# Flamingo layer, last stage: pairs of GELU outputs added by GpSimd ahead of TensorE's strip sums, low part ahead of the output combinations

## The chip, the cores and the metric

The kernel runs on one core of a Trainium2 chip. The metric is device time in microseconds (us) for one launch. The engines are TensorE (PE, with its weight loads as PEld), VectorE (DVE), ScalarE (ACT), GpSimd (POOL) and SyncE (SP), which issues the output's transfer here. Each runs its own queue in program order; they meet through semaphores.

## The reference, cut to what matters

The layer has four residual steps: cross attention, a routed expert layer, a second attention by delays, and a ternary feed-forward layer. The change lies in the last alone, on 16384 tokens of 256 features, with 1024 hidden features:

```python
h = jnp.einsum('btd,hd->bth', x, absmean(W_fc))
h = jax.nn.gelu(h, approximate=False)
h = layernorm(h, ln_w, ln_b)
return jnp.einsum('bth,dh->btd', h, absmean(W_proj))
...
x = x + jnp.tanh(g_ffn[1]) * _L1_ffn_ref(_layernorm(x, axis=-1), ...)
```

The input `x` is normalised over its 256 features, and the GELU outputs again over the 1024 hidden features. The second normalisation needs, per token, the sum of the GELU outputs and the sum of their squares.

## The kernel before, in words

The last stage is the function `ternary_ffn`. It works in 32 turns `q` of 512 tokens (`G`, four blocks of 128: `SC`), two turns to an iteration of a loop, and in eight chunks `f` of 128 hidden features each. Hidden features lie on the partitions, tokens along a row of 512. Each engine has its own function with a loop over the turns and the eight steps; this order, written out by hand, is what decides what stands behind what.

- TensorE: `hidden(q, p, f)` (L1788) multiplies a chunk, four matmuls of 512 columns, since the input is held as a high and a low bf16 part. `back(q, p, f)` (L1800) multiplies the finished chunk by the second weights, eight matmuls of 256 columns, three steps later (`LAG`). `half_sum(q, r)` (L1814) adds half of the chunks over the partitions: rows of ones times the f32 GELU outputs (`hf`) and their squares (`hq`), in four strips of 32 rows that add up in one bank, eight matmuls. In the trace each of these f32 matmuls has two records, so a half sum has sixteen. `sums` (L1821) adds the strips, and `turn(q, c)` (L1777) transposes the next turn's normalised input.
- ScalarE: per chunk the GELU (L1861), a scaled copy to bf16, the high part (L1865), and the square (L1867). `high` (L1853) copies a transposed input to bf16, `sum_out` (L1873) takes the strip sums out of their bank.
- VectorE: `chunk(q, f)` (L1969) makes the low part of a chunk out of `hf` and the high part. `stats` (L1946, L1952) and `normalise` (L1959) prepare the next turn's input, `low_part` (L1965) its low bf16 part. `moments` (L1974 to L1980) makes mean and variance of the hidden features, `add` (L1984, L1986) the factors, and `add_rows` the output combinations: L1995 reads PSUM, L1999 reads two tensors in SBUF.
- GpSimd: `deviation(q + 1)` (L1893, L1897) and `deviation2(q - 1)` (L1902, L1906) make the reciprocal deviations of the input and of the hidden features; `finish(q - 1)` (L1911) adds a constant row to the four output blocks, which SyncE then stores.

A turn's sums and output are finished in the turn after it: its last three `back` calls, its second half sum and its output combinations are done between the steps of the next turn.

Of the kernel before, what the change touches and what calls it, by code (L numbers as in the profile page):

```python
# [11 lines left out]
ALU = mybir.AluOpType  # L12
# [1710 lines left out]
def ternary_ffn(nc, ctx, K):  # L1723
# [15 lines left out]
    def sem(name):  # L1739
        return new_signal(nc, K, "h_" + name)  # L1740
# [14 lines left out]
    osb = sb("osb", [P, SC, D])  # L1755
    tbank, sbank, hb, yb = banks[0], banks[1], banks[2:4], banks[4:8]
    (bns, mvs, ves, rss, xhs, tmm, th, tl, hmm, hfs, hqs, hh, hl, used, halves, s12s, sum_mm, m12s, msqs, vars_,
     ve2s, rs2s, cas, cbs, o1, o2, o3, stored, shares) = (sem(x) for x in (
        "bn", "mv", "ve", "rs", "xhat", "t_mm", "t_high", "t_low", "h_mm", "h", "h_square", "h_high", "h_low",
        "h_used", "h_half_summed", "h_sums", "sum_mm", "means", "mean_square", "variance", "ve2", "rs2",  # L1760
        "ca", "cb", "out1", "out2", "out3", "stored", "share"))
    outv = K.out.rearrange("(q s) p d -> q p s d", s=SC)

    def y_of(p, s):
# [3 lines left out]
    with nc.Block() as block:  # L1768

        @block.tensor  # L1770
        def _(pe):
            def turn(q, c):
                pe.wait_ge(xhs, q + 1)
                if c or not first(q, 1):
                    pe.wait_ge(tl, DC * q + c)
                for s in range(SC):
                    mm = pe.transpose(tbank[:, s * P:(s + 1) * P], xh[:, s, c * P:(c + 1) * P], K.ident[:, :])  # L1777
                mm.then_inc(tmm, 1)

            def hidden(q, p, f):  # L1780
                if f == 0:
                    pe.wait_ge(tl, DC * (q + 1))
                if f >= 2 or not first(q, 1):
                    pe.wait_ge(hfs, q * FC + f - 1)
                k = 0
                for part in range(2):
                    for c in range(DC):
                        mm = pe.matmul(hb[f % 2][:, :], wf[:, c, f * P:(f + 1) * P], xT[:, p, part, c, :],  # L1788
                                       start=k == 0, stop=k == 3)
                        k += 1  # L1790
                mm.then_inc(hmm, 1)

            def back(q, p, f):
                pe.wait_ge(hl, q * FC + f + 1)
                if f == 0 and not first(q, 2):
                    pe.wait_ge(o1, SC * (q - 1))

                for s in range(SC):
                    for part in range(2):
                        mm = pe.matmul(y_of(p, s), hT[:, f % RH, part, s * P:(s + 1) * P], wp[:, f, :],  # L1800
                                       start=f == 0 and part == 0 and s % 2 == 0,
                                       stop=f == FC - 1 and part == 1 and s % 2 == 1)
                mm.then_inc(used, 1)

            def half_sum(q, r):

                pe.wait_ge(hqs, q * FC + (r + 1) * HALF)
                if r == 0 and not first(q, 1):
                    pe.wait_ge(m12s, q)
                for i in range(0, HALF, 2):  # L1810
                    for k, src in enumerate((hf, hq)):
                        for j in range(2):
                            at = 64 * k + 32 * j
                            mm = pe.matmul(sbank[at:at + 32, :], K.ones[:, 0:32], src[:, r * HALF + i + j, :],  # L1814
                                           start=r == 0 and i == 0, stop=r == 1 and i == HALF - 2)
                mm.then_inc(halves, 1)

            def sums(q, p):
                pe.wait_ge(s12s, q + 1)
                for s in range(SC):  # L1820
                    mm = pe.matmul(sbank[:, 2 * s:2 * s + 2], s12[:, s * P:(s + 1) * P], share[:, :], start=True, stop=True)  # L1821
                mm.then_inc(sum_mm, 1)

            pe.wait_ge(shares, 3)
            turn(0, 0)
            turn(0, 1)
            for q, p, h in steps(pe, nq):
                for f in range(FC):
                    hidden(q, p, f)
                    if f >= LAG:  # L1830
                        back(q, p, f - LAG)
                    elif not first(q, 1):
                        back(q - 1, 1 - p, f + FC - LAG)
                    if f == 1 and not first(q, 1):
                        half_sum(q - 1, 1)
                    if f == 3 and not first(q, 1):
                        sums(q - 1, 1 - p)
                    if f == 5:
                        half_sum(q, 0)
                    if f in (4, 6) and not last(q, nq, 1):  # L1840
                        turn(q + 1, (f - 4) // 2)
            for f in range(FC - LAG, FC):
                back(nq - 1, 1, f)
            half_sum(nq - 1, 1)
            sums(nq - 1, 1)

        @block.scalar
        def _(act):
            def high(q, p, c):
                act.wait_ge(tmm, DC * q + c + 1)  # L1850
                if c == 0 and not first(q, 2):
                    act.wait_ge(hmm, (q - 1) * FC)
                act.activation(xT[:, p, 0, c, :], tbank[:, :], ACT.Copy).then_inc(th, 1)  # L1853

            def chunk(q, f):
                act.wait_ge(hmm, q * FC + f + 1)
                if not first(q, 1):
                    act.wait_ge(hl, (q - 1) * FC + f + 1)
                    if f % HALF == 0:
                        act.wait_ge(halves, 2 * (q - 1) + f // HALF + 1)  # L1860
                act.activation(hf[:, f, :], hb[f % 2][:, :], ACT.Gelu).then_inc(hfs, 1)  # L1861
                act.wait_ge(hfs, q * FC + f + 1)
                if f >= RH or not first(q, 1):
                    act.wait_ge(used, q * FC + f - RH + 1)
                act.activation(hT[:, f % RH, 0, :], hf[:, f, :], ACT.Copy, scale=lnw[:, f:f + 1]  # L1865
                               ).then_inc(hh, 1)
                act.activation(hq[:, f, :], hf[:, f, :], ACT.Square).then_inc(hqs, 1)  # L1867

            def sum_out(q):
                act.wait_ge(halves, 2 * q + 2)  # L1870
                if not first(q, 1):
                    act.wait_ge(sum_mm, q)
                act.activation(s12[:, :], sbank[:, :], ACT.Copy).then_inc(s12s, 1)  # L1873

            high(0, 0, 0)
            high(0, 0, 1)
            for q, p, h in steps(act, nq):
                for f in range(FC):
                    if f in (5, 7) and not last(q, nq, 1):
                        high(q + 1, 1 - p, (f - 5) // 2)  # L1880
                    chunk(q, f)
                    if f == 1 and not first(q, 1):
                        sum_out(q - 1)
            sum_out(nq - 1)

        @block.gpsimd
        def _(pool):
# [11 lines left out]
            def deviation2(q):  # L1899
# [5 lines left out]
                    pool.wait_ge(cas, q)  # L1905
                pool.tensor_tensor(rs2[:, :], ve2[:, :], half4, ALU.pow).then_inc(rs2s, 1)  # L1906

            def finish(q):
                for s in range(SC):
                    pool.wait_ge(o2, SC * q + s + 1)  # L1910
                    pool.tensor_tensor(osb[:, s, :], osb[:, s, :], gu2[:, :], ALU.add).then_inc(o3, 1)  # L1911
# [7 lines left out]
            for q, p, h in steps(pool, nq):  # L1919
                if not last(q, nq, 1):  # L1920
                    deviation(q + 1)
                for f in (3, 7):
                    if f == 3 and not first(q, 1):
                        deviation2(q - 1)
                    if f == 7 and not first(q, 1):
                        finish(q - 1)
            deviation2(nq - 1)
            finish(nq - 1)

# [9 lines left out]
        def _(dve):  # L1939
# [65 lines left out]
            low_part(0, 0, 1)  # L2005
            for q, p, h in steps(dve, nq):
                for f in range(FC):
                    if f == 1 and not last(q, nq, 1):
                        stats(q + 1)
                    if f == 3 and not last(q, nq, 1):  # L2010
                        normalise(q + 1)
                    if f == 4 and not first(q, 1):
                        moments(q - 1)
                    if f == 5 and not first(q, 1):
                        add(q - 1)
                        add_rows(q - 1, 1 - p, (0, 1))
                    if f == 7 and not first(q, 1):
                        add_rows(q - 1, 1 - p, (2, 3))
                    if f in (5, 7) and not last(q, nq, 1):
                        low_part(q + 1, 1 - p, (f - 5) // 2)  # L2020
                    chunk(q, f)
            moments(nq - 1)
            add(nq - 1)
# [107 lines left out]
```

## Time and profile before

| what | value |
|---|---|
| median of 3 runs | 4107.33 us (4104.44 to 4110.76) |
| the profiled execution | 4104.81 us |
| its span, first to last instruction | 4103.2 us |
| its mean granted TensorE clock | 0.962 of full speed |
| PE busy over the whole span | 3694.9 us (90%) |
| DVE busy | 2530.6 us (62%) |
| ACT busy | 2314.1 us (56%) |
| POOL busy | 1705.1 us (42%) |

The shares are means over eight stages with different limits. The last stage takes the last 700 us of the span, and its steady turns begin some 40 us into it. A row such as `PE h_bank L1788 <- DVE h_xT L1965: 47.1, 31, 1.7` in the view of waits says who waited, at which line, for whom, for how long in total, how many times, and the longest.

### The profile page before, as it was taken

How to read it: one execution, taken by the hardware profiler on the slowest of the kernel's cores; microseconds unless marked ns; L12 is line 12 of the kernel's file. 1: busy time of each engine (PE TensorE's matmuls, PEld its weight loads, DVE VectorE, ACT ScalarE, POOL GpSimd, SP SyncE). 2: the span in 40 equal slices, each digit the busy share in tenths (PEclk: the TensorE clock that was granted, in tenths of full speed). 3: DMA queues.
4: the chain of work that ended last, by engine and by line, in shares of the span. 5: the costliest groups of instructions: out<-in, count | busy, mean ns of one | idle time of the engine just before them, and what ended most of it. 6: DMA issues, size and time to landing. Idle time of an engine off the chain costs nothing. (4 is left out here: it accounts for less than half of the span.)

```text
span 4103.2 us, 90936 instructions
## 1 busy us (share of the span) xinstructions
PE 3694.9 (90%) x25376; PEld 2508.4 (61%) x25556; DVE 2530.6 (62%) x6213; ACT 2314.1 (56%) x7623; POOL 1705.1 (42%) x2108
## 2 busy tenths in 40 slices
PE   7999999999999999710999999998899798999998
PEld 4666666666666666410666666665566695555554
DVE  5888888888888888730333333333777335666665
ACT  4777777777777777445222222222454236777776
POOL 3555555555555555366011111100677631333333
PEclk9999999999999999855999999999999899999999
DMA  1111111111111111033111111111333351000000
GB/s 51 37 36 38 38 38 38 38 38 38 37 36 37 38 38 38 11 119 106 67 67 66 66 66 66 56 46 42 99 107 105 101 150 31 26 26 26 20 26 31
DMA packets 177818, 219.88 MB, mean 54 GB/s; under 512 B 25321, under 2 KB 144876, under 8 KB 177772
## 3 DMA queue, kind: packets, MB, share of 16 engines
q1 hardware_dynamic: 155916, 150.11, 12.0%
q0 software_dynamic: 16096, 48.25, 3.9%
q10 hardware_dynamic: 5760, 20.97, 1.3%
q8 instruction: 21, 0.34, 0.0%
q14 instruction: 25, 0.20, 0.0%
HBM read 143.62 MB, written 75.63 MB: 53 GB/s over the span
## 5 line engine op out<-in xcount | busy, mean ns | idle before, releaser
L525 ACT ACTIVATE a_pr<-a_bank,a_negm 128x128 f32<-128x128 f32 x2048 | 734.4, 393 | 334.5 <-PE a_bank L433 328.0
L344 POOL TENSOR_TENSOR a_km<-a_kT,a_headmask 128x1024 f32<-128x1024 f32 x256 | 596.4, 2351 | 201.8 <-DVE a_kT L645 201.8
L425 PE MATMUL a_bank<-a_km,a_qT 128*128 128x512 f32 x1024 | 578.9, 647 | 0.0
L1218 DVE SCALAR_TENSOR_TENSOR d_hT<-d_hb,d_hT 128x512 bf16<-128x512 f32 x320 | 219.0, 691 | 552.2 <-ACT d_hT L1188 552.2
L1188 ACT ACTIVATE d_hT<-d_hb 128x512 bf16<-128x512 f32 x320 | 190.4, 597 | 557.7 <-PE d_hb L1139 556.3
L1139 PE MATMUL d_hb<-d_tT,d_w 128*128 128x512 bf16 x1820 | 446.7, 380 | 39.9 <-DVE d_hT L1218 31.6
L525 ACT ACTIVATION_READ_ACCUMULATOR a_pr<-a_bank,a_negm 128x1 f32 x2048 | 475.6, 232 | 0.0
L1151 PE MATMUL d_yb<-d_w,d_hT 128*128 128x256 bf16 x3840 | 458.4, 273 | 0.0
L631 DVE TENSOR_REDUCE a_negm<-a_bank 128x4 f32<-128x512 f32 x512 | 351.9, 687 | 164.8 <-PE a_bank L425 84.2
L1151 PEld LDWEIGHTS d_yb<-d_w,d_hT 128*128 128x128 bf16 x3840 | 375.7, 98 | 94.7
L636 DVE TENSOR_TENSOR a_pT<-a_bank,a_pT 128x512 bf16<-128x512 f32 x512 | 350.6, 685 | 8.7 <-ACT a_pT L549 1.3
L1969 DVE SCALAR_TENSOR_TENSOR h_hT<-h_hf,h_lnw,h_hT 128x512 bf16<-128x512 f32 x256 | 192.5, 752 | 226.4 <-ACT h_hT L1865 226.4
L549 ACT ACTIVATE a_pT<-a_bank 128x512 bf16<-128x512 f32 x512 | 328.5, 642 | 0.4 <-PE a_bank L433 0.4
L433 PE MATMUL a_bank<-ident,a_pr 128*128 128x128 f32 x2048 | 325.4, 282 | 0.0
L1139 PEld LDWEIGHTS d_hb<-d_tT,d_w 128*128 128x128 bf16 x1920 | 184.9, 98 | 220.8 <-DVE d_hT L1218 51.2
L1788 PE MATMUL h_bank<-h_xT,h_wf 128*128 128x512 bf16 x945 | 249.6, 381 | 55.7 <-DVE h_xT L1965 48.9
L1112 POOL CAST d_w<-d_staging 128x2048 bf16<-128x2048 f32 x14 | 26.4, 1885 | 602.3 <-PE d_yb L1151 559.7
L1800 PE MATMUL h_bank<-h_wp,h_hT 128*128 128x256 bf16 x2048 | 265.1, 273 | 0.6 <-DVE h_hT L1969 0.6
L1800 PEld LDWEIGHTS h_bank<-h_wp,h_hT 128*128 128x128 bf16 x2048 | 200.3, 98 | 78.0 <-DVE h_hT L1969 0.9
L1356 POOL DMA_INDIRECT e_eo<-eout,e_at x128 | 128.3, 1002 | 269.0 <-DVE e_at L1443 234.0
L351 POOL TENSOR_SCALAR a_ve<-a_mv 128x1 f32<-128x1 f32 x128 | 24.5, 192 | 515.7 <-DVE a_mv L683 515.7
L1861 ACT ACTIVATE h_hf<-h_bank 128x512 f32<-128x512 f32 x256 | 150.8, 589 | 130.2 <-PE h_bank L1788 117.5
(272 smaller groups left out, 7980.5 us busy)
## 6 DMA issues: line engine op xcount, KB each, us to landing
d_rows<-disp SPq DMA_DIRECT2D x41, 512.0 KB, 3.2
disp<-a_zeros SPq DMA_DIRECT2D x128, 160.0 KB
eout<-d_ys ACTq DMA_DIRECT2D x40, 512.0 KB, 2.6
a_xin<-x SPq DMA_DIRECT2D x128, 128.0 KB
a_cin<-ctx SPq DMA_DIRECT2D x128, 128.0 KB
e_cin<-ctx SPq DMA_DIRECT2D x128, 128.0 KB
g_cin<-ctx SPq DMA_DIRECT2D x128, 128.0 KB, 2.3
out<-h_osb SPq DMA_DIRECT2D x32, 512.0 KB, 2.9
```

The costliest lines, as they stand in the source:

```text
L344: pool.tensor_tensor(km[:, p, c * HC:(c + 1) * HC, :], kT[:, c, :].unsqueeze(1).broadcast_to([P, HC, P]), headmask[:, :, :], ALU.mult).the ...
L425: pe.matmul(sbank[u % 2][:, :], qT[:, p, c, :], km[:, p, u * UNIT:(u + 1) * UNIT, :], start=False, stop=True).then_inc(smm, 1)
L433: mm = pe.transpose(tbank[u % 2][:, j * P:(j + 1) * P], pr[:, u % 2, j, :], K.ident[:, :])
L525: ex = act.activation(pr[:, u % 2, j, :], sbank[u % 2][:, j * P:(j + 1) * P], ACT.Exp, bias=negm[:, u % 2, j:j + 1], accum_out=den[:, p, u ...
L549: act.activation(pT[:, u % 2, 0, :, :].rearrange("p a k -> p (a k)"), tbank[u % 2][:, :], ACT.Copy).then_inc(pTa, 1)
L631: dve.tensor_reduce(negm[:, u % 2, :], sbank[u % 2][:, :].rearrange("p (a k) -> p a k", k=P), AX.X, ALU.max, negate=True).then_inc(negs, 1)
L636: dve.tensor_tensor(pT[:, u % 2, 1, :, :].rearrange("p a k -> p (a k)"), tbank[u % 2][:, :], pT[:, u % 2, 0, :, :].rearrange("p a k -> p ( ...
L1139: mm = pe.matmul(bank[:, 0:G], w1[:, ep, wp, c * FF + f * P:c * FF + (f + 1) * P], tT[:, tp, c, :], start=k == 0, stop=k == 5)
L1151: mm = pe.matmul(yb[s][:, 0:D], hT[:, f % RING, hp, s * P:(s + 1) * P], w2[:, ep, wp, f * D:(f + 1) * D], start=f == 0 and hp == 0 and wp ...
L1218: dve.scalar_tensor_tensor(hT[:, f % RING, 1, :], hb[f % 2][:, 0:G], 0.0, hT[:, f % RING, 0, :], ALU.max, ALU.subtract).then_inc(hl, 1)
L1788: mm = pe.matmul(hb[f % 2][:, :], wf[:, c, f * P:(f + 1) * P], xT[:, p, part, c, :], start=k == 0, stop=k == 3)
L1800: mm = pe.matmul(y_of(p, s), hT[:, f % RH, part, s * P:(s + 1) * P], wp[:, f, :], start=f == 0 and part == 0 and s % 2 == 0, stop=f == FC ...
```

## The change

GpSimd gets two new functions. `pair_squares(q, i)` adds the squares of chunk 2i+1 into those of chunk 2i, in place; `pair_rows(q, i)` does it for the GELU outputs themselves, after VectorE has read both chunks (semaphore `hl`). Four of each are done in a turn. TensorE's half sum waits for those sums (`hps`, `qps`) instead of the squares, and has four matmuls instead of eight. To give the sums time, the second half sum of a turn stands in step 2 instead of 1, the first in step 6 instead of 5, the sums in step 4 instead of 3, and the transposes in steps 3 and 5 instead of 4 and 6. VectorE's statistics and its normalising stand one step earlier, its moments and factors one step later, and the two low parts are in steps 4 and 6, there ahead of the output combinations.

```diff
@@ -1804,15 +1804,15 @@
 
             def half_sum(q, r):
 
-                pe.wait_ge(hqs, q * FC + (r + 1) * HALF)
+                pe.wait_ge(hps, q * HALF + 2 * r + 2)
+                pe.wait_ge(qps, q * HALF + 2 * r + 2)
                 if r == 0 and not first(q, 1):
                     pe.wait_ge(m12s, q)
-                for i in range(0, HALF, 2):
-                    for k, src in enumerate((hf, hq)):
-                        for j in range(2):
-                            at = 64 * k + 32 * j
-                            mm = pe.matmul(sbank[at:at + 32, :], K.ones[:, 0:32], src[:, r * HALF + i + j, :],
-                                           start=r == 0 and i == 0, stop=r == 1 and i == HALF - 2)
+                for k, src in enumerate((hf, hq)):
+                    for j in range(2):
+                        at = 64 * k + 32 * j
+                        mm = pe.matmul(sbank[at:at + 32, :], K.ones[:, 0:32], src[:, 4 * r + 2 * j, :],
+                                       start=r == 0, stop=r == 1)
                 mm.then_inc(halves, 1)
 
             def sums(q, p):
@@ -1831,14 +1831,14 @@
                         back(q, p, f - LAG)
                     elif not first(q, 1):
                         back(q - 1, 1 - p, f + FC - LAG)
-                    if f == 1 and not first(q, 1):
+                    if f == 2 and not first(q, 1):
                         half_sum(q - 1, 1)
-                    if f == 3 and not first(q, 1):
+                    if f == 4 and not first(q, 1):
                         sums(q - 1, 1 - p)
-                    if f == 5:
+                    if f == 6:
                         half_sum(q, 0)
-                    if f in (4, 6) and not last(q, nq, 1):
-                        turn(q + 1, (f - 4) // 2)
+                    if f in (3, 5) and not last(q, nq, 1):
+                        turn(q + 1, (f - 3) // 2)
             for f in range(FC - LAG, FC):
                 back(nq - 1, 1, f)
             half_sum(nq - 1, 1)
@@ -1876,10 +1876,10 @@
             high(0, 0, 1)
             for q, p, h in steps(act, nq):
                 for f in range(FC):
-                    if f in (5, 7) and not last(q, nq, 1):
-                        high(q + 1, 1 - p, (f - 5) // 2)
+                    if f in (4, 6) and not last(q, nq, 1):
+                        high(q + 1, 1 - p, (f - 4) // 2)
                     chunk(q, f)
-                    if f == 1 and not first(q, 1):
+                    if f == 2 and not first(q, 1):
                         sum_out(q - 1)
             sum_out(nq - 1)
 
@@ -1904,6 +1904,14 @@
                 if not first(q, 1):
                     pool.wait_ge(cas, q)
                 pool.tensor_tensor(rs2[:, :], ve2[:, :], half4, ALU.pow).then_inc(rs2s, 1)
+
+            def pair_squares(q, i):
+                pool.wait_ge(hqs, q * FC + 2 * i + 2)
+                pool.tensor_tensor(hq[:, 2 * i, :], hq[:, 2 * i, :], hq[:, 2 * i + 1, :], ALU.add).then_inc(qps, 1)
+
+            def pair_rows(q, i):
+                pool.wait_ge(hl, q * FC + 2 * i + 2)
+                pool.tensor_tensor(hf[:, 2 * i, :], hf[:, 2 * i, :], hf[:, 2 * i + 1, :], ALU.add).then_inc(hps, 1)
 
             def finish(q):
                 for s in range(SC):
@@ -1919,11 +1927,18 @@
             for q, p, h in steps(pool, nq):
                 if not last(q, nq, 1):
                     deviation(q + 1)
-                for f in (3, 7):
-                    if f == 3 and not first(q, 1):
-                        deviation2(q - 1)
-                    if f == 7 and not first(q, 1):
-                        finish(q - 1)
+                pair_squares(q, 0)
+                pair_rows(q, 0)
+                if not first(q, 1):
+                    deviation2(q - 1)
+                pair_squares(q, 1)
+                pair_rows(q, 1)
+                pair_squares(q, 2)
+                pair_rows(q, 2)
+                pair_squares(q, 3)
+                pair_rows(q, 3)
+                if not first(q, 1):
+                    finish(q - 1)
             deviation2(nq - 1)
             finish(nq - 1)
 
@@ -2005,19 +2020,19 @@
             low_part(0, 0, 1)
             for q, p, h in steps(dve, nq):
                 for f in range(FC):
-                    if f == 1 and not last(q, nq, 1):
+                    if f == 0 and not last(q, nq, 1):
                         stats(q + 1)
-                    if f == 3 and not last(q, nq, 1):
+                    if f == 2 and not last(q, nq, 1):
                         normalise(q + 1)
-                    if f == 4 and not first(q, 1):
+                    if f in (4, 6) and not last(q, nq, 1):
+                        low_part(q + 1, 1 - p, (f - 4) // 2)
+                    if f == 5 and not first(q, 1):
                         moments(q - 1)
-                    if f == 5 and not first(q, 1):
+                    if f == 6 and not first(q, 1):
                         add(q - 1)
                         add_rows(q - 1, 1 - p, (0, 1))
                     if f == 7 and not first(q, 1):
                         add_rows(q - 1, 1 - p, (2, 3))
-                    if f in (5, 7) and not last(q, nq, 1):
-                        low_part(q + 1, 1 - p, (f - 5) // 2)
                     chunk(q, f)
             moments(nq - 1)
             add(nq - 1)
```

The semaphores `hps` and `qps` are new. In the pieces of order below, of GpSimd and of VectorE, the lines of the kernel after are its own: L1910 is `pair_squares`, L1914 `pair_rows` and L1919 `finish` (L1911 before).

GpSimd's queue in one whole turn, from `deviation(q + 1)` to `finish(q - 1)`, before:

```order
L1893 TENSOR_SCALAR h_ve<-h_mv 128x4
L1897 TENSOR_TENSOR h_rs<-h_ve,half 128x4
L1902 TENSOR_SCALAR h_ve<-h_var 128x4
L1906 TENSOR_TENSOR h_rs<-h_ve,half 128x4
L1911 TENSOR_TENSOR h_osb<-h_osb,h_gu 128x256 x4
```

After, from the same `deviation(q + 1)` on, in the same turn:

```order
L1893 TENSOR_SCALAR h_ve<-h_mv 128x4
L1897 TENSOR_TENSOR h_rs<-h_ve,half 128x4
L1910 TENSOR_TENSOR h_hq<-h_hq 128x512
L1914 TENSOR_TENSOR h_hf<-h_hf 128x512
L1902 TENSOR_SCALAR h_ve<-h_var 128x4
L1906 TENSOR_TENSOR h_rs<-h_ve,half 128x4
L1910 TENSOR_TENSOR h_hq<-h_hq 128x512
L1914 TENSOR_TENSOR h_hf<-h_hf 128x512
```

Two more pairs follow, and only then the four output adds L1919, with the next turn's L1893 behind them: eight adds have come between one turn's first deviation and the next one's, six of them behind the second deviation (L1902, L1906).

VectorE's queue around the factors (`add`) and the first two rows of `add_rows`, in the same turn, before:

```order
L1984 TENSOR_SCALAR h_ca<-h_rs,gates 128x4
L1986 SCALAR_TENSOR_TENSOR h_cb<-h_ca,h_m 128x4
L1995 SCALAR_TENSOR_TENSOR h_osb<-h_bank,h_ca,xres 128x256 x2
L1999 SCALAR_TENSOR_TENSOR h_osb<-h_u,h_cb,h_osb 128x256 x2
L1965 TENSOR_TENSOR h_xT<-h_bank,h_xT 128x512
```

After, at the same place (L1980 is the low part, L1984 the chunk, L1999 and L2001 the factors, L2010 and L2014 the output combinations):

```order
L1980 TENSOR_TENSOR h_xT<-h_bank,h_xT 128x512
L1999 TENSOR_SCALAR h_ca<-h_rs,gates 128x4
L2001 SCALAR_TENSOR_TENSOR h_cb<-h_ca,h_m 128x4
L2010 SCALAR_TENSOR_TENSOR h_osb<-h_bank,h_ca,xres 128x256 x2
L2014 SCALAR_TENSOR_TENSOR h_osb<-h_u,h_cb,h_osb 128x256 x2
L1984 SCALAR_TENSOR_TENSOR h_hT<-h_hf,h_lnw,h_hT 128x512
```

The low part has moved from behind the combinations to ahead of the factors.

## Rows read from the trace of the kernel before

**Rows 1.** Stretch 3600 to 3700: us; each engine's busy us (instructions); granted clock, DMA, GB/s
```profile
3600.00:3700.00 100.00, 92.05 (x676) 55.65 (x692) 64.77 (x168) 75.33 (x129) 32.80 (x39) 1.00 0.08 26
```

**Rows 2.** Chain that ended last, one turn: start us, us, what
```profile
3705.49 0.61 DVE h_xT L1965
3706.10 0.36 issue
3706.46 0.81 PE h_bank L1788 x3
3707.27 0.87 PE h_bank L1800 x8
3708.14 0.86 PE h_bank L1788 x4
...
3709.88 1.85 PE h_bank L1814 x16
...
3715.31 0.79 PE h_bank L1821 x8
...
3717.86 0.44 PE h_bank L1777 x4
```

**Rows 3.** Waits of TensorE, last stage: total us, times, longest
```profile
PE h_bank L1788 <- DVE h_xT L1965: 47.1, 31, 1.7
```

**Rows 4.** Timeline, one chunk's way: start us, us, instruction [idle before it]
```profile
3707.49 0.60 ACT L1861 ACTIVATE h_hf<-h_bank 128x512 f32<-128x512 f32 x1 [1.59 <-PE h_bank L1788]
3708.20 0.72 ACT L1865 ACTIVATE h_hT<-h_hf,h_lnw 128x512 bf16<-128x512 f32 x1
3708.82 0.62 ACT L1867 ACTIVATE h_hq<-h_hf 128x512 f32<-128x512 f32 x1
3708.95 0.75 DVE L1969 SCALAR_TENSOR_TENSOR h_hT<-h_hf,h_lnw,h_hT 128x512 bf16<-128x512 f32 x1 [2.20 <-ACT h_hT L1865]
```

**Rows 5.** Timeline of VectorE and GpSimd: statistics, normalising, moments, deviation, combination
```profile
3709.62 1.40 DVE L1946 BATCH_NORM_STATS2 h_st<-xres 128x6 f32 x4
...
3714.95 1.38 DVE L1959 TENSOR_SCALAR h_xh<-xres,h_mv,h_rs 128x256 f32 x4
...
3716.91 0.15 DVE L1974 TENSOR_SCALAR h_m<-h_bank 128x8 f32<-128x8 f32 x1
...
3717.66 0.19 POOL L1902 TENSOR_SCALAR h_ve<-h_var 128x4 f32<-128x4 f32 x1 [4.41 <-DVE h_var L1980]
...
3718.01 1.01 POOL L1906 TENSOR_TENSOR h_rs<-h_ve,half 128x4 f32<-128x4 f32 x1 [0.16 <-POOL h_ve L1902]
...
3719.21 0.22 DVE L1984 TENSOR_SCALAR h_ca<-h_rs,gates 128x4 f32<-128x4 f32 x1
...
3719.97 0.88 DVE L1995 SCALAR_TENSOR_TENSOR h_osb<-h_bank,h_ca,xres 128x256 f32<-128x256 f32 x2 [0.34 <-DVE h_cb L1986]
...
4076.29 0.19 POOL L1902 TENSOR_SCALAR h_ve<-h_var 128x4 f32<-128x4 f32 x1 [9.88 <-DVE h_var L1980]
```

**Rows 6.** Single lines: duration ns min/median/max, first and last start
```profile
L344 POOL TENSOR_TENSOR a_km<-a_kT,a_headmask x256: 2340/2351/2363, 34.1 to 1690.2; 128x1024 f32<-128x1024 f32 x128
L1911 POOL TENSOR_TENSOR h_osb<-h_osb,h_gu x128: 717/908/1302, 3446.3 to 4098.4; 128x256 f32<-128x256 f32 x128
L1969 DVE SCALAR_TENSOR_TENSOR h_hT<-h_hf,h_lnw,h_hT x256: 718/751/1217, 3417.5 to 4085.1; 128x512 bf16<-128x512 f32 x128
L1893 POOL TENSOR_SCALAR h_ve<-h_mv x32: 201/531/533, 3406.2 to 4049.2; 128x4 f32<-128x4 f32 x32
```

**Rows 7.** Timeline, the last turn, where GpSimd's adds meet VectorE
```profile
4079.94 2.04 POOL L1911 TENSOR_TENSOR h_osb<-h_osb,h_gu 128x256 f32<-128x256 f32 x2 [2.35 <-DVE h_osb L1999]
4080.17 1.22 DVE L1969 SCALAR_TENSOR_TENSOR h_hT<-h_hf,h_lnw,h_hT 128x512 bf16<-128x512 f32 x1
...
4095.79 3.30 POOL L1911 TENSOR_TENSOR h_osb<-h_osb,h_gu 128x256 f32<-128x256 f32 x4 [2.69 <-DVE h_osb L1999]
```

**Rows 8.** Timeline of TensorE around 3205
```profile
3203.34 0.28 PE L1403 MATMUL e_bank<-e_brow,e_dc 3*128 3x257 bf16 x1
3207.27 0.80 PE L1552 MATMUL f_bank<-f_idft,spec 128*128 128x128 f32 x2 [3.65 <-DMA f_idft<-idft]
```

**Rows 9.** Stretch 3207 to 3227, columns as in Rows 1
```profile
3207.00:3227.00 20.00, 7.15 (x18) 5.10 (x18) 4.66 (x20) 0.40 (x1) 0.00 (x0) 0.51 0.15 40
```

More of the change, by code:

```diff
@@ L1757, in ternary_ffn @@
     (bns, mvs, ves, rss, xhs, tmm, th, tl, hmm, hfs, hqs, hh, hl, used, halves, s12s, sum_mm, m12s, msqs, vars_,
-     ve2s, rs2s, cas, cbs, o1, o2, o3, stored, shares) = (sem(x) for x in (
+     ve2s, rs2s, cas, cbs, o1, o2, o3, stored, shares, hps, qps) = (sem(x) for x in (
         "bn", "mv", "ve", "rs", "xhat", "t_mm", "t_high", "t_low", "h_mm", "h", "h_square", "h_high", "h_low",
         "h_used", "h_half_summed", "h_sums", "sum_mm", "means", "mean_square", "variance", "ve2", "rs2",
-        "ca", "cb", "out1", "out2", "out3", "stored", "share"))
+        "ca", "cb", "out1", "out2", "out3", "stored", "share", "h_paired", "square_paired"))
     outv = K.out.rearrange("(q s) p d -> q p s d", s=SC)
```

## Prediction, before the change was run

> **What bounds the kernel now.** I read the stretches first, then the chain, then the waits, then single rows of one turn. Only the last stage changes. In its steady part TensorE is busy 92 of 100 us, ScalarE 75, VectorE 65, GpSimd 33, at granted clock 1.00 [rows 1]. One turn (512 tokens) takes 21.10 us: the deviation op L1902 stands at 3717.66 and, 17 turns later, at 4076.29 [rows 5]. The chain of a turn is almost all TensorE: hidden 0.86 and back 0.87 per chunk, eight of each, 1.85 for each of two half sums, 0.79 for the sums, 0.44 for each of two transposes [rows 2]. It leaves TensorE once, where `hidden(q, 0)` waits for VectorE's low part, which stands behind the output combinations: 47.1 us in 31 turns, 1.52 each [rows 3].
>
> **What is removed.** (1) Half of the strip sums. A half sum goes from 16 records to 8, so 1.85 becomes about 0.93: 2 x 0.92 = 1.84 us a turn of TensorE. (2) The second low part moves ahead of the output combinations, in VectorE's step 6, so the 1.52 us wait should go. If TensorE stayed the bound, a turn would take 21.10 - 1.84 - 1.52 = 17.74 us. ScalarE's 75 of 100 us says that it could nearly follow (0.75 x 21.1 = 15.8).
>
> **What is added: eight GpSimd adds of 128x512 a turn.** No row shows that size. The nearest are the 128x256 add L1911, at least 0.717, and the 128x1024 product L344, 2.351 at the median [rows 6]; on the line between them 512 elements take 0.717 + 1.634/3 = 1.26 us. Eight are 10.1 us. GpSimd's old ops are four output adds (2.9) and two deviations (about 1.4 each), so 15.7 us alone, inside 21.1. The upper bound of an add is that of the line's steeper reading, in proportion to L1911's 0.717 (1.43); the lower, half of L344 (1.18). I take 1.26, since both ends are two-input f32 ops.
> The Trainium skill (GPSIMD Reference, section 3.1) gives 4497 ns for a 2048-element f32 add, so an estimate by proportion is 1.12 us; six of the eight stand on the loop below, and by that figure it would be 0.8 us a turn shorter, some 4152 us. Its section 4.1 advises VectorE for elementwise adds, at twice the speed; this change does the opposite.
>
> **The adds also exclude VectorE's ops with two SBUF inputs.** At 4080.17 a VectorE chunk took 1.22 instead of 0.75 [rows 6, 7]. The first of the GpSimd pair begun at 4079.94 ended near 4080.85 (median 0.91), the chunk 0.54 later at 4081.39, and the second GpSimd op 0.59 after that, at 4081.98. So they take turns. A blocked chunk needs 0.54 after release, a blocked 256-element output combination half, 0.27; a blocked GpSimd add 0.59 for 256 and, with 256 more at 2.13 ns, 1.13 for 512. VectorE has eight chunks and four such combinations a turn: 8 x 1.13 + 4 x 0.59 + 8 x 0.54 + 4 x 0.27 = 16.8 us of turns at the port. It fits, but only if GpSimd never waits.
>
> **It does wait, since its order is fixed.** In a turn its queue is: deviation(q+1), pair 0, deviation2(q-1), pairs 1 to 3, finish(q-1) (a pair is a sum of squares and a sum of rows). deviation2 waits for VectorE's moments in step 5, so pairs 1 to 3 are held behind it although their data are there; and the next turn's deviation stands behind pair 3 and four output adds, while VectorE waits for it in step 2 and has all later chunks queued behind that wait. I follow this loop, with zero at the end of VectorE's chunk 4.
> - Moments and deviation2: from L1974 at 3716.91 to the end of L1906 at 3719.02 [rows 5], so GpSimd is free at 2.1. TensorE's hidden 5 stands one hidden, one back and the sums behind hidden 4, which started 3.24 before zero (below), so at -0.7; chunk 5 ends 3.24 later and holds the port until 2.5.
> - Pair 1: 2.5 + 1.13 + 1.13 = 4.8. TensorE is ready for `half_sum(q, 0)` at 3.2 (two hidden, two back and a transpose from -0.7), waits for it, starts at 5.0, and hidden 7 starts at 5.95. Its GELU starts 1.03 later, the scaled copy 0.71 after that, and the square ends 1.24 behind the copy's start [rows 4]: 8.9. That releases the last squares' sum.
> - The port meanwhile: squares 2 to 5.9, combination 6.2, rows 2 to 7.3, combination 7.6, chunk 6 to 8.3, two PSUM combinations (0.88 [rows 5]) to 9.1, then squares 3 (1.13), a combination blocked (0.27), one unblocked (about 0.5) and chunk 7 (about 0.7): 11.7. Rows 3 end at 13.0.
> - finish(q-1): four adds and VectorE's chunks 0 and 1 in turn, 4 x 0.59 + 2 x 0.54 + 0.1 = 3.6 (four beside output combinations took 3.30 [rows 7]): 16.6.
> - deviation(q+2): 0.20 (the shortest L1893 [rows 6]) + 0.16 + 1.02 gives 18.0; VectorE starts 0.19 later (3719.21 behind 3719.02) and normalises for 1.38: 19.6 [rows 5].
> - TensorE, idle since about 16, starts the transpose 0.25 later (my estimate for a semaphore and a weight load, under the 0.36 us that stand behind a low part in the chain [rows 2]), 0.44; hidden 4 starts at 20.3. From hidden's start to the chunk's end it is 3.24 (3706.46 to 3708.95 + 0.75 [rows 2, 4]): **23.6 us**.
> So the loop is 2.5 us a turn longer than 21.10. TensorE's 3.36 us are hidden under it: gone as work, come back as waiting at the half sum (1.8) and above all at the transpose (3.9). VectorE's stats (1.40 [rows 5]) lie in the same shadow. The deviation was hidden before, since GpSimd stood waiting for it.
>
> **Sum.** The loop closes fully between turns 1 and 30, 29 times: 29 x 2.5 = 72.5. The interval after turn 0 has no output work and that ahead of turn 31 no deviation; there the shorter TensorE work shows, by my estimate -1.5 and -1.8. In the tail a last pair of adds (1.3) stands against the shorter half sum (-0.9), about 0. Together +69 on the profiled execution's 4104.8, so 4174; the median of the runs is 2.5 above it, so **4176 us**.
>
> **Rivals.**
> (A) TensorE stays the bound, because GpSimd's queue slips out of the loop (its adds are quicker than the line, or the port takes less). 31 x (17.74 - 21.10) = -104: 4003 us. For it speaks GpSimd's low share of 33 in 100. Against it: even with no exclusion at all the loop is long. Without it pair 1's two adds follow straight on and end at 2.1 + 2 x 1.26 = 4.6 and square 7 at 8.6 at the latest; squares 3 and rows 3 then end at 11.1, finish at 14.0, deviation at 15.4, and the rest is 5.5: 20.9. That is (B).
> (B) The exclusion costs next to nothing: loop 20.9, 29 x -0.2 - 3.3 = -9, 4098 us, the edge of no difference. Against it stand the rows of the tail, where the two engines met and both were late.
> (C) The clock falls as well. My walk leaves TensorE idle for 3.9 us a turn. At 3203.62 it stood 3.65 us, and the granted clock of 3207 to 3227 was 0.51, the lower level of 1.2 GHz, though longer gaps follow in that stretch [rows 8, 9]; the gaps of 1.67 us in the present turns leave it at 1.00. If every turn paid the transpose and hidden 4 again, 0.44 + 0.86 = 1.3, that is 29 x 1.3 = 38: 4214 us. Which turns would pay I can't tell.
> (D) The change does less than it says: the low part is still late. It stands after ScalarE's copy in step 6 now; if a wait of 1.5 stayed, it would be hidden in the loop, and the time is the forecast's. No case of its own.
>
> **How the numbers follow.** Forecast 0.62, C 0.16 (both slower), B 0.09, A 0.13. An error of the walk by 1 us a turn is 29 us, which for the forecast alone gives 4145 to 4205. For 8 in 10 the range reaches B below, 4096, and past C above, 4224; outside lie A and a little beyond C. Some 0.2%, 8 us, is what a measurement of this kernel can tell from no change: faster 0.17, same 0.06, slower 0.77.
>
> **What would show it.** Right: turns of 23 to 24 us; GpSimd's share of a stretch near 80; TensorE waiting for GpSimd's pair sums at the first half sum and for VectorE's normalised rows at the first transpose, some 4 us each turn; VectorE waiting for the deviation ahead of its normalising; chunks and combinations well over 0.75 and 0.48; adds of 1.2 us and more. Wrong: adds of 0.8 us, no wait at the transpose, or TensorE at 95 in 100. Turns under 21 with TensorE continuous would mean that GpSimd's order doesn't bind and the loop is the wrong picture.

## The result, and the profile after

| what | before | after |
|---|---|---|
| median | 4106.2 us (4 runs) | 4287.65 us (4 runs, 4284.27 to 4291.23) |
| ratio of the times | | 1.044, 95% interval 1.0422 to 1.0458 |
| span of the profiled execution | 4103.2 us | 4286.1 us |
| mean granted TensorE clock | 0.962 | 0.938 |

The kernel became slower by 181 us. The forecast had the sign, and a loop of the right shape, but 4176 us: the measured time lies above its range. A turn now takes 27.31 us against 21.13 (mean distance between the ends of VectorE's fifth chunk, turns 5 to 25), where the prediction's walk along the loop said 23.6.

A stretch of 100 us of the steady turns after, to be set beside [rows 1] (same columns: PE, PEld, DVE, ACT and POOL busy, granted clock, DMA share, GB/s):

```profile
3600.00:3700.00 100.00, 76.17 (x458) 46.85 (x459) 68.77 (x125) 55.27 (x94) 59.34 (x57) 0.85 0.06 21
```

TensorE has 458 records where it had 676, and it is no longer the bound. GpSimd went from 33 to 59 in 100, short of the 80 that the prediction named as a sign, and the granted clock from 1.00 to 0.85.

The waits of the last stage after (who waits, for whom: total us, times, longest). They answer to [rows 3], whose wait for the low part is gone:

```profile
POOL h_ve L1902 <- DVE h_var L1995: 220.4, 32, 7.7
...
PE h_bank L1777 <- DVE h_xh L1974: 158.6, 30, 5.5
...
DVE h_xh L1974 <- POOL h_rs L1897: 82.1, 30, 2.9
...
PE h_bank L1814 <- POOL h_hf L1914: 30.2, 27, 2.4
```

The three waits of the loop stand there: GpSimd for the moments (7 us a turn), VectorE's normalising (L1974) for the deviation (2.7), TensorE's first transpose (L1777) for the normalising (5.3). The wait at the half sum is 1.1 us each time.

The same loop in one turn, in the timeline of the kernel after (start, us, instruction; x is how many are merged):

```profile
3826.75 0.75 DVE L1984 SCALAR_TENSOR_TENSOR h_hT<-h_hf,h_lnw,h_hT 128x512 bf16<-128x512 f32 x1 [1.77 <-ACT h_hT L1865]
3828.25 0.17 DVE L1989 TENSOR_SCALAR h_m<-h_bank 128x8 f32<-128x8 f32 x1 [0.75 <-PE h_bank L1821]
...
3829.29 1.02 POOL L1906 TENSOR_TENSOR h_rs<-h_ve,half 128x4 f32<-128x4 f32 x1
3830.28 1.27 POOL L1910 TENSOR_TENSOR h_hq<-h_hq 128x512 f32<-128x512 f32 x1
3831.51 1.72 POOL L1914 TENSOR_TENSOR h_hf<-h_hf 128x512 f32<-128x512 f32 x1
...
3836.61 0.61 ACT L1867 ACTIVATE h_hq<-h_hf 128x512 f32<-128x512 f32 x1
...
3839.18 0.74 DVE L1984 SCALAR_TENSOR_TENSOR h_hT<-h_hf,h_lnw,h_hT 128x512 bf16<-128x512 f32 x1
3839.84 1.39 DVE L1961 BATCH_NORM_STATS2 h_st<-xres 128x6 f32 x4
3839.99 1.28 POOL L1914 TENSOR_TENSOR h_hf<-h_hf 128x512 f32<-128x512 f32 x1 [1.42 <-DVE h_hT L1984]
3841.23 3.69 POOL L1919 TENSOR_TENSOR h_osb<-h_osb,h_gu 128x256 f32<-128x256 f32 x4
3845.28 1.02 POOL L1897 TENSOR_TENSOR h_rs<-h_ve,half 128x4 f32<-128x4 f32 x1
3846.27 1.26 POOL L1910 TENSOR_TENSOR h_hq<-h_hq 128x512 f32<-128x512 f32 x1
3846.43 3.17 DVE L1974 TENSOR_SCALAR h_xh<-xres,h_mv,h_rs 128x256 f32 x4 [2.78 <-POOL h_rs L1897]
3847.49 1.31 POOL L1914 TENSOR_TENSOR h_hf<-h_hf 128x512 f32<-128x512 f32 x1
...
3849.65 1.12 PE L1777 MATMUL h_bank<-ident,h_xh 128*128 128x128 f32 x4 [5.42 <-DVE h_xh L1974]
3850.56 1.91 PE L1788 MATMUL h_bank<-h_xT,h_wf 128*128 128x512 bf16 x4
...
3853.90 0.75 DVE L1984 SCALAR_TENSOR_TENSOR h_hT<-h_hf,h_lnw,h_hT 128x512 bf16<-128x512 f32 x1 [1.77 <-ACT h_hT L1865]
3855.72 0.17 DVE L1989 TENSOR_SCALAR h_m<-h_bank 128x8 f32<-128x8 f32 x1 [1.07 <-PE h_bank L1821]
```

With zero at the end of chunk 4 (3827.50), the walk of the prediction can be laid beside it:

| end of | walk | measured | step longer by |
|---|---|---|---|
| deviation2 | 2.1 | 2.8 | 0.7 |
| rows 1 (pair 1) | 4.8 | 5.7 | 0.2 |
| square 7 | 8.9 | 9.7 | -0.1 |
| chunk 7 | 11.7 | 12.4 | -0.1 |
| rows 3 | 13.0 | 13.8 | 0.1 |
| four output adds | 16.6 | 17.4 | 0.0 |
| deviation | 18.0 | 18.8 | 0.0 |
| normalising | 19.6 | 22.1 | 1.7 |
| start of hidden 4 | 20.3 | 23.1 | 0.3 |
| chunk 4 | 23.6 | 27.15 | 0.8 |

Two things are missing from the walk. The normalising takes 3.17 us where 1.38 was put, and it takes it while GpSimd does the two sums of pair 0. And TensorE's first steps behind its wait run at half speed: hidden 4 takes 1.91 instead of 1.03. The stretch there, and the ones beside it:

```profile
3820.00:3848.00 28.00, 20.60 (x128) 12.70 (x128) 20.05 (x37) 15.82 (x27) 17.36 (x18) 0.88 0.07 23
3848.00:3858.50 10.50, 8.85 (x35) 5.78 (x36) 4.85 (x10) 3.46 (x6) 2.75 (x4) 0.51 0.00 0
3858.50:3875.00 16.50, 13.41 (x95) 7.70 (x93) 12.77 (x25) 12.59 (x22) 13.12 (x13) 1.00 0.08 27
```

The clock fell to its lower level, 1.2 GHz, in TensorE's wait of 5.42 us, and stayed there over the transposes, hidden 4, a back, the sums and hidden 5. The late sums kept the moments waiting (1.07 in the rows above). The first 0.7 us of the table is that same wait, carried over from the turn before.

### The profile page after: what moved, and what is told of

Same layout as the page of the kernel before. It is cut to its first block and busy times, and to the rows that moved or that the text cites. A ratio compares the mean times of both kernels' runs of the same rounds, so it can differ in the third digit from the quotient of the medians.

```text
span 4286.1 us, 90542 instructions
## 1 busy us (share of the span) xinstructions
PE 3742.8 (87%) x25044; PEld 2539.3 (59%) x25044; DVE 2700.6 (63%) x6213; ACT 2317.2 (54%) x7623; POOL 2013.0 (47%) x2364
## 3 DMA queue, kind: packets, MB, share of 16 engines
q10 hardware_dynamic: 5760, 20.97, 1.2%
## 5 line engine op out<-in xcount | busy, mean ns | idle before, releaser
L1139 PE MATMUL d_hb<-d_tT,d_w 128*128 128x512 bf16 x1920 | 462.7, 381 | 34.4 <-DVE d_hT L1218 31.7
L1984 DVE SCALAR_TENSOR_TENSOR h_hT<-h_hf,h_lnw,h_hT 128x512 bf16<-128x512 f32 x256 | 230.4, 919 | 119.0 <-ACT h_hT L1865 118.9
L1788 PE MATMUL h_bank<-h_xT,h_wf 128*128 128x512 bf16 x1024 | 296.3, 417 | 1.4 <-DVE h_xT L1980 1.4
L1800 PE MATMUL h_bank<-h_wp,h_hT 128*128 128x256 bf16 x2048 | 294.8, 292 | 2.8 <-DVE h_hT L1984 2.8
L1800 PEld LDWEIGHTS h_bank<-h_wp,h_hT 128*128 128x128 bf16 x2048 | 214.9, 105 | 103.2 <-issue 19.9
```

Source lines behind the costliest of these rows:

```text
L1139: mm = pe.matmul(bank[:, 0:G], w1[:, ep, wp, c * FF + f * P:c * FF + (f + 1) * P], tT[:, tp, c, :], start=k == 0, stop=k == 5)
L1984: dve.scalar_tensor_tensor(hT[:, f % RH, 1, :], hf[:, f, :], lnw[:, f:f + 1], hT[:, f % RH, 0, :], ALU.mult, ALU.subtract).then_inc(hl, 1)
```

## The experiments

Theory 1: GpSimd's adds exclude VectorE's normalising (one waits while the other's op runs), although it reads one tensor only. Theory 2: the clock falls in the gap and its cost lies on the loop. If both hold, a kernel without the two effects must take what the walk says. The rivals: the adds were priced too low, the normalising is slow for another reason, or the clock's fall is hidden. A summary first; the turn is measured as above, "normalising" is the sum of the mean times of its four ops, which overlap a little: 1.6 in the table is 1.38 from the first start to the last end.

| kernel | ratio to before, interval | turn us | normalising us | clock, 3600 to 3700 |
|---|---|---|---|---|
| after | 1.044 (1.0422 to 1.0458) | 27.31 | 3.4 | 0.85 |
| order alone | 0.9878 (0.9862 to 0.9895) | 19.50 | 1.6 | 1.00 |
| pair 0 held | 1.0294 (1.0277 to 1.0311) | 25.31 | 1.6 | 0.90 |
| gap filled | 1.0296 (1.0279 to 1.0313) | 25.08 | 3.4 | 1.00 |
| held and filled | 1.0168 (1.0151 to 1.0185) | 23.29 | 1.6 | 1.00 |
| deviation ahead | 1.0199 (1.0182 to 1.0216) | 23.95 | 3.1 | 0.91 |
| two pairs | 1.0096 (1.0079 to 1.0113) | 22.59 | 4.2 | 0.93 |
| queue reordered | 1.0128 (1.0111 to 1.0145) | 22.87 | 3.1 | 0.93 |
| half adds, held | 1.0027 (1.0016 to 1.0039) | 21.88 | 1.6 | 0.93 |
| half adds, held, filled | 0.9981 (0.9971 to 0.9990) | 20.97 | 1.6 | 1.00 |
| two pairs, held | 0.9903 (0.9888 to 0.9919) | 19.86 | 1.6 | 1.00 |
| reordered, held | 1.0202 (1.0188 to 1.0216) | 23.89 | 1.6 | 1.00 |
| low part alone | 0.9911 (0.9894 to 0.9927) | 19.89 | 1.6 | 1.00 |

**The order without the adds.**

```diff
-                pe.wait_ge(hps, q * HALF + 2 * r + 2)
-                pe.wait_ge(qps, q * HALF + 2 * r + 2)
+                pe.wait_ge(hqs, q * FC + (r + 1) * HALF)
...
-                pair_squares(q, 0)
-                pair_rows(q, 0)
...
```

> Part alone: the new order of steps and of the low part, without the pair adds; the half sums read all eight chunks again. Theory (GpSimd's adds make the loop): GpSimd is nearly idle again, TensorE is the bound and the 1.52 us wait for the low part is gone: 21.10 - 1.52 = 19.6 us a turn, 31 x -1.5 = -47, 4059 us. Rival (the new order itself costs something, for instance the later sums and moments): turns of 21 us or more, 4106 us and above.

4056.46 us. The stretch is filled with TensorE:

```profile
3600.00:3700.00 100.00, 100.00 (x740) 60.53 (x738) 75.59 (x180) 80.70 (x139) 37.24 (x42) 1.00 0.08 26
```

So the reordering is worth about what the removed wait was worth (1.63 us a turn against 1.52), and the whole loss is the adds' and what they do: 27.31 - 19.50 = 7.8 us a turn, for 1.84 us of TensorE. This is the fastest kernel of the study, faster than the kernel before and the one after.

**The first pair held back.** GpSimd stands idle behind that pair anyway, until the moments come.

```diff
+                if not last(q, nq, 1):
+                    pool.wait_ge(xhs, q + 2)
                 pair_squares(q, 0)
```

> GpSimd waits with the first pair of a turn until VectorE has normalised the next input. Theory 1 (the adds exclude VectorE's one-input tensor_scalar too): the four normalising ops go from 3.2 to 1.4 us, the turn from 27.3 to 25.5, 29 x -1.8 = -52, 4235 us; if TensorE's shorter gap also lets the clock stay up in some turns, down to 4165. Rival (the normalising was slow for another reason, the adds only held back by two-input ops): the four ops stay at 3.2 us, and the held adds make it 4287 us or more.

4228.81 us, 25.31 a turn: 2.0 less. The normalising, minimum, median and maximum in ns, in the kernel after and in this one:

```profile
L1974 DVE TENSOR_SCALAR h_xh<-xres,h_mv,h_rs x128: 399/406/1367, 3407.8 to 4231.6; 128x256 f32 x112, 128x256 f32<-128x256 f32 x16
```
```profile
L1976 DVE TENSOR_SCALAR h_xh<-xres,h_mv,h_rs x128: 403/408/415, 3409.4 to 4176.4; 128x256 f32 x112, 128x256 f32<-128x256 f32 x16
```

No op is above 0.415 where the longest was 1.367. So it was the adds beside them that held these ops: theory 1 stands, and the rival that the ops were slow by themselves falls.

**The gap filled.**

```diff
+                    if f == 3 and not last(q, nq, 1):
+                        for _ in range(20):
+                            pe.matmul(tbank[:, :], wf[:, 0, 0:P], xT[:, p, 0, 0, :], start=True, stop=True)
                     if f in (3, 5) and not last(q, nq, 1):
```

> Ahead of the first transpose of a turn TensorE does 20 more matmuls of 512 columns (4.3 us) into the transposes' bank, where it only waits; results unused. Theory 2 (the gap lets the clock fall, and the loop runs through TensorE at half speed): granted clock 1.00 in the stage, turn 27.3 - 2.4 = 24.9, 29 x -2.4 = -70, 4218 us, the normalising still 3.2. Rival (the loop lies in GpSimd's queue and the clock's fall is hidden in it): clock 1.00 and the time within 10 us of 4287.

4227.22 us, 25.08 a turn: 2.2 less, for more work on TensorE. The granted clock is 1.00, and the normalising is as slow as in the kernel after (3.4). Theory 2 stands; the clock's fall is not hidden.

**Both.** The two edits together, with 13 matmuls.

> Both: the first pair held until the normalising is done, and 13 extra matmuls (2.8 us) in the shorter gap. Theories 1 and 2 together: 27.3 - 1.8 - 2.4 = 23.1 us a turn, which is nearly the 23.6 of the blind walk: 4165 us. If one of them is empty, the time is that of the other edit alone.

4174.72 us, 23.29 a turn. The two terms nearly add up (2.0 and 2.2 against 4.0); between the two filled kernels, both at clock 1.00, the hold alone is worth 25.08 - 23.29 = 1.8 us a turn, 52.5 us. What is left is the walk within 0.3 us a turn. That the time also comes within 1.3 us of the forecast is in part luck, since 29 turns shorter by 0.3 would be 9 us. The steps agree as well: with zero at the end of a chunk 4 (3705.70) they end at 2.0, 4.6, 8.6, 11.3, 12.7, 16.3, 17.7, 19.2, 19.8 (start of hidden 4) and 23.2, and none differs in length from the walk's by over 0.2 us. VectorE's lines at both ends of that turn:

```profile
3704.69 1.01 DVE L1989 SCALAR_TENSOR_TENSOR h_hT<-h_hf,h_lnw,h_hT 128x512 bf16<-128x512 f32 x1
...
3723.54 1.38 DVE L1979 TENSOR_SCALAR h_xh<-xres,h_mv,h_rs 128x256 f32 x4 [2.79 <-POOL h_rs L1900]
...
3727.92 1.01 DVE L1989 SCALAR_TENSOR_TENSOR h_hT<-h_hf,h_lnw,h_hT 128x512 bf16<-128x512 f32 x1
```

So an add priced too low is not the cause.

**GpSimd's queue in another order.** `deviation(q + 1)` ahead of the output adds:

```diff
                 if not last(q, nq, 1):
                     deviation(q + 1)
+                if not first(q, 2):
+                    finish(q - 2)
                 pair_squares(q, 0)
...
                 pair_rows(q, 3)
-                if not first(q, 1):
-                    finish(q - 1)
+            finish(nq - 2)
```

> GpSimd does the next turn's deviation ahead of the four output adds instead of behind them (the output adds go into the next turn). Theory (the order of GpSimd's queue is what makes the loop): VectorE normalises about 3.1 us sooner, TensorE's gap shrinks to some 2 us, the clock stays up: 27.3 - 3.1 - 2.4 = 21.8 us a turn, 29 x -5.5 = -160, 4127 us. Rival (GpSimd and the port are simply full): the wait comes back elsewhere, 4190 us or more.

4188.51 us. It is near the rival's figure, but the rows show the first collision again: the normalising now falls on the output adds (3.1 us a turn), TensorE still waits 2.6 us for it, and the clock is 0.91. I had left that out of the 21.8. Whether the rest of the 23.95 is load was not separated.

**Half of the adds.** Pairs 0 and 1 alone, deviation2 behind pair 1:

```diff
...
+                if r == 0:
+                    pe.wait_ge(hps, q * 2 + 2)
+                    pe.wait_ge(qps, q * 2 + 2)
+                else:
+                    pe.wait_ge(hqs, q * FC + FC)
...
                 pair_squares(q, 0)
                 pair_rows(q, 0)
+                pair_squares(q, 1)
+                pair_rows(q, 1)
                 if not first(q, 1):
                     deviation2(q - 1)
-                pair_squares(q, 1)
-                pair_rows(q, 1)
...
-                if not first(q, 1):
                     finish(q - 1)
```

> Only the first two pairs of a turn are added by GpSimd; the second half sum reads its four chunks itself, as before. GpSimd does the second deviation behind pair 1, then the output adds. Theory: GpSimd's queue is short enough to stay out of the loop, TensorE is the bound with 0.92 us less than in the order alone: 21.10 - 1.52 - 0.92 = 18.7 us a turn, 31 x -2.4 = -76, 4030 us. Rival (what the adds take from VectorE at the port outweighs it): 4056 us, the order alone, or more.

4146.66 us, a miss of 117, on the rival's side (4056 or more). VectorE's and GpSimd's timelines of one turn point to the reason:

```profile
3709.73 4.15 DVE L1975 TENSOR_SCALAR h_xh<-xres,h_mv,h_rs 128x256 f32 x4 [1.01 <-POOL h_rs L1903]
```
```profile
3709.58 1.26 POOL L1916 TENSOR_TENSOR h_hq<-h_hq 128x512 f32<-128x512 f32 x1
3710.80 1.31 POOL L1920 TENSOR_TENSOR h_hf<-h_hf 128x512 f32<-128x512 f32 x1
3712.47 1.26 POOL L1916 TENSOR_TENSOR h_hq<-h_hq 128x512 f32<-128x512 f32 x1 [0.35 <-ACT h_hq L1873]
```

The four ops end behind three adds. With the same hold as above ahead of pair 0:

> As the kernel with two pairs, but GpSimd starts the first pair only when VectorE has normalised the next input. There the four normalising ops took 4.2 us among the adds and TensorE stood 2.4 us a turn for them. Theory (that collision, and nothing about the load, made the two-pair kernel slow): they go back to 1.6 us, the clock stays up, TensorE is the bound: 22.6 - 2.6 - 0.9 = 19.1 us a turn, 4041 us, faster than the order alone. Rival (other VectorE ops at the port still delay TensorE): 4056 us or more.

4065.53 us: 81 us back for one wait, which shows the collision as the main cost. But it misses 4041 and does not beat the order alone. TensorE is busy 95 in 100 at clock 1.00: it has 0.92 us less work a turn than in the order alone, and over 1 us more of small waits. In the timeline a chunk takes 1.76 us and a 128x4 op of the moments 1.19 while adds run. This is the rival, as far as it goes; which of those waits costs most was not tried.

**All four pairs, deviation2 behind pair 1.**

```diff
+                if not first(q, 2):
+                    finish(q - 2)
                 pair_squares(q, 0)
                 pair_rows(q, 0)
-                if not first(q, 1):
-                    deviation2(q - 1)
                 pair_squares(q, 1)
                 pair_rows(q, 1)
+                if not first(q, 1):
+                    deviation2(q - 1)
...
```

> All four pairs, GpSimd's queue in another order: deviation, the output adds of two turns ago, pairs 0 and 1, deviation2, pairs 2 and 3. Theory (order): GpSimd never waits long, its own 15.7 us and some of the 7 us of blocking make a turn, about 20 us: 4106 - 31 x 1.1 = 4072 us. Rival (load): every VectorE op at the port blocks it, 22 us or more a turn, 4134 us and above.

4159.38 us, 22.87 a turn. GpSimd is busy 78 in 100. The queue's order, with what it gives back in clock (0.93 for 0.85), is worth 27.31 - 22.87 = 4.4 us a turn, but the turn is above 22 us, as the rival had it, and not 20. With GpSimd held ahead of the output adds:

> As the kernel with all four pairs and GpSimd's queue reordered, with GpSimd waiting for the normalising ahead of the output adds and the pairs. Theory: the normalising goes from 3.15 to 1.6 us and the clock stays up: 22.9 - 1.5 - 1.0 = 20.4 us a turn, 4084 us. Rival (GpSimd is full, and holding it costs as much as it gives): 22.9 us a turn again, 4159 us.

4187.18 us: slower. The normalising is at 1.6 and the clock at 1.00, and yet the turn is 1 us longer; between 3440 and 4050 TensorE now waits 68.5 us for the pair sums and VectorE 49.5 for deviation2. With everything on GpSimd, holding it costs even more than it gives, 28 us more: the rival's reason was right, its 4159 too low.

**Adds of half the width**, on the kernel with pair 0 held:

```diff
-                pool.tensor_tensor(hq[:, 2 * i, :], hq[:, 2 * i, :], hq[:, 2 * i + 1, :], ALU.add).then_inc(qps, 1)
+                pool.tensor_tensor(hq[:, 2 * i, 0:256], hq[:, 2 * i, 0:256], hq[:, 2 * i + 1, 0:256], ALU.add).then_inc(qps, 1)
```

> As the kernel with the first pair held, but each pair add covers 256 of 512 columns: half of the tokens get wrong sums. Theory (the adds' size is the price of the loop): six adds on the loop are 0.55 us shorter each, 23.4 - 3.3 = 20.1 us a turn, TensorE's gap is gone and the clock stays up: 29 x -1.0 = -29 against before, 4077 us. Rival (a fixed price per add or the waits themselves): 4229 us, as with full adds, less what the clock returns, 4175 us.

4118.28 us, between the two. The kernel leaves out the sums of the other 256 columns. It settles nothing, since TensorE's gap of some 2.2 us still let the clock fall (0.93). With ten matmuls in the gap:

> Adds of 256 columns, the first pair held, and 10 extra matmuls (2.1 us) in TensorE's gap, so that the clock stays up; to be read against the kernel with full adds, held and filled, 23.29 us a turn. Half of the tokens get wrong sums. Theory (the adds' size is the price of what is left): 23.3 less six adds' 0.55 and some blocking, about 20.0 us a turn, 4071 us. Rival (the order of the queue is the price, whatever the adds take): 22.5 us or more, 4149 us.

4098.04 us at clock 1.00: 20.97 a turn against 23.29 with full adds. That is 2.3 of the 3.3 us expected, and 2.3 of the 3.8 us by which the kernel held and filled stands above the order alone (23.29 - 19.50). So the adds' size is most of the price of what is left; what makes the rest was not separated.

**The low part alone**, in the kernel before:

```diff
+                    if f in (5, 7) and not last(q, nq, 1):
+                        low_part(q + 1, 1 - p, (f - 5) // 2)
                     if f == 5 and not first(q, 1):
                         add(q - 1)
...
-                    if f in (5, 7) and not last(q, nq, 1):
-                        low_part(q + 1, 1 - p, (f - 5) // 2)
                     chunk(q, f)
```

> The kernel before with one edit, VectorE's low parts ahead of the factors and the output combinations in steps 5 and 7. Theory (the wait for the low part was all that the order gave back): 21.1 - 1.52 = 19.6 us a turn, 4059 us, the time of the order alone. Rival (the earlier steps are needed for it, since ScalarE's copy now ends just ahead): 4080 us or more.

4068.76 us, 19.89 a turn: 1.24 of the 1.63 us that the whole order gives. The earlier steps add 0.4: without them TensorE still waits 0.2 us a turn for the low part.

## Why the prediction was wrong

- **TensorE's work and the low part.** Right: the order alone gave -1.63 us a turn (1.52 expected), and the half sum is eight records.
- **The price of an add.** Right: 1.26 from the line between two sizes, and measured at least that (minimum, median, maximum in ns):

```profile
L1910 POOL TENSOR_TENSOR h_hq<-h_hq x128: 1261/1271/1776, 3420.0 to 4266.7; 128x512 f32<-128x512 f32 x128
```

  The estimate of 1.12 us that the prediction worked out from the Trainium skill (GPSIMD Engine Reference, section 3.1) is below the least measured, 1.26. No run here puts these adds on VectorE, so the advice of section 4.1 of the same page of the Trainium skill was not tried.
- **The loop through GpSimd's queue.** Right in its places and, apart from two terms, in its sizes: the kernel without these two takes 23.29 us a turn, the walk 23.6. With the 2.2 us of the clock and the 1.8 of the normalising that is the 27.31 measured.
- **The step that failed: "The adds also exclude VectorE's ops with two SBUF inputs", and the term "normalises for 1.38" that rests on it.** The exclusion reaches further. It holds one-input f32 `tensor_scalar` ops on SBUF as well: 3.17 us instead of 1.38 in the turn shown. That is 1.8 us a turn and 52.5 us with the clock at 1.00, and 2.0 us a turn and 4287.65 - 4228.81 = 59 us with what the shorter gap gives back in clock. The trace of before had shown it twice, in the first stage (at 26.94 and 39.71, 0.81 and 0.80 us), and the walk made no use of it. Here is first VectorE's normalising of that stage beside a GpSimd add of 0.72 us, in the timeline, then the same line over the whole run (minimum, median, maximum in ns):

```profile
26.88 0.72 POOL L337 TENSOR_TENSOR xres<-a_xin,a_gbias 128x256 f32<-128x256 f32 x1
...
26.94 0.81 DVE L624 TENSOR_SCALAR a_xhat<-a_xin,a_mv,a_rs 128x256 f32<-128x256 f32 x1 [0.75 <-POOL a_rs L335]
```
```profile
L624 DVE TENSOR_SCALAR a_xhat<-a_xin,a_mv,a_rs x128: 392/405/806, 26.9 to 1682.6; 128x256 f32<-128x256 f32 x128
```

  Line L1959 itself never met an add in the kernel before, so its own rows couldn't tell. With the 3.17 us of the rows after it the walk would have stood at 21.4 (18.2 + 3.17) at the end of the normalising. The measured 22.1 has the 0.7 of the late moments on top. `bn_stats` on one SBUF tensor, by contrast, took its 0.41 us an op beside an add (3839.84 in the turn shown, four in 1.39). The Trainium skill (SBUF — State Buffer, section "SBUF: two separate sides") names two kinds of VectorE op as exclusive with GpSimd, those in a 2-port mode and those with two SBUF inputs. For the second kind the rows agree [rows 7]; which mode the `tensor_scalar` ran in no run here shows, as its 0.41 us alone is no shorter than the 0.41 of `bn_stats` on as many elements.
- **The clock.** This term the sum put at nothing. It stood as rival C with 0.16, at 1.3 us a turn, and belonged in the forecast: the walk itself had a gap of 3.9 us, and the row at hand, 3.65 us, had been followed by a fall [rows 8, 9]. Measured, filling the gap is worth 2.2 us a turn and 60 us. C was also too cheap, since the sums at half speed hold the moments, and so the next turn's whole loop, by 0.7 to 1.1.
- **Rivals A and B** (the bound stays TensorE, the exclusion costs nothing) fell. The sum of the forecast and C, 4214, was still below the measured time by 74; the normalising is the missing part.
- **The range.** It took in the errors of the walk one at a time (and 29 us below 4176 is 4147, not 4145). Both missing terms lengthen the same loop, and the first makes the second worse: 5.4 us of gap where 3.9 were seen.

## What to carry to other kernels

Moving work to an idle engine is to be priced by that engine's queue: what stands behind the new work in program order, and who waits for that, matters more than its busy share. Before giving GpSimd elementwise work, look in the trace for every kind of VectorE op that ever met a GpSimd op, and take the longest of each kind, not the median. A new wait on TensorE should also be priced with the work that follows it at the lower clock, where the traces show falls after such waits. A wait that keeps two engines apart can pay (81 us with two pairs) or cost (28 us with all four pairs and the queue reordered): it pays where the held engine has time to spare.

## What had not been expected of the hardware

- A `tensor_scalar` of 0.41 us took up to 1.37 us beside adds, and even 128x4 ops waited (the factor op L2001: 0.16 before, 1.15 on the mean after).
- The clock fell in waits shorter than the 3.65 us known before. In the kernel with two pairs TensorE waited 2.4 us a turn on the mean (2.9 at most), and the stretch was granted 0.93:

```profile
PE h_bank L1777 <- DVE h_xh L1975: 69.6, 29, 2.9
```

  The kernel before, with 1.5 us a turn (1.7 at most), kept 1.00 [rows 1, 3]. So did the kernel reordered and held, though TensorE waited up to 2.4 us at its half sums. The length of one wait does not decide it alone.
